# One joint inverse root a step on GpSimd in the channel mix, and unread products on TensorE ahead of its waits

## The diff under test

In the channel mix the two powers of a step, that of sequence s and that of the router for sequence s - 3, become one operation over [128, 2, 4] numbers, with joint tiles for their inputs and results and one semaphore. VectorE writes its two variances into the halves of a joint tile. The attention keeps two operations. A new helper, keep_clock, issues n products of a tile of ones (bf16, 128 x 512) into a bank whose contents are overwritten before they are read. TensorE gets such products: in the time mix ahead of the last two projections (12 and 24), in the channel mix ahead of the first transpose (22) and the first product (10), in each experts block ahead of the first two tiles (20 and 5), and in the attention ahead of the first transpose (44), of some parts of sequences 1 and 2 (12, 5, 5) and of the last two outputs (3 and 3).

```diff
--- before.py
+++ after.py
@@ -95,6 +95,14 @@
                 part(s - lag, (s - lag) % 2, (s - lag) // 2)
 
 
+def keep_clock(pe, m, bank, n):
+
+
+    ones = m.ones_b[:].unsqueeze(1).to_broadcast([P, T4, P])
+    for _ in range(n):
+        pe.matmul(bank[:].rearrange("p (j c) -> p j c", c=P), m.ones_b[:], ones, start=True, stop=True, skip_group_check=True)
+
+
 def tile_blocks(t):
 
     return T4 if t < BIG else T4 // 2
@@ -170,7 +178,7 @@
         self.tile_landed = sb("tile_landed", [1, XTILES], I32)
         self.zeros = sb("zeros", [P, SEQ])
         self.filler = sb("filler_rows", [P, ROWS // P, ROWW])
-        self.half = sb("minus_half", [P, T4])
+        self.half = sb("minus_half", [P, 2, T4])
         self.banks = [ctx.enter_context(nc.psum_tensor(f"bank{b}", [P, 512], FP32)) for b in range(8)]
 
         self.carrier = ctx.enter_context(nc.semaphore("carrier"))
@@ -288,7 +296,7 @@
                 pool.wait_ge(var_ready, i + 1)
                 if past(i, 2):
                     pool.wait_ge(normed, i - 1)
-                pool.tensor_tensor(rs[b][:], rv[b][:], m.half[:], ALU.pow).then_inc(rstd_ready, 1)
+                pool.tensor_tensor(rs[b][:], rv[b][:], m.half[:, 0, :], ALU.pow).then_inc(rstd_ready, 1)
                 pool.wait_ge(rstd_ready, i + 1)
                 pool.tensor_tensor(nb[b][:], nm[b][:], rs[b][:], ALU.mult).then_inc(shift_ready, 1)
 
@@ -453,6 +461,8 @@
                 pe.matmul(psR[:], W["r"], xm[b][:], start=True, stop=True).then_inc(kvr_done, 1)
 
             def project(i, b, h):
+                if isinstance(i, int) and i >= SEQS - 2:
+                    keep_clock(pe, m, m.banks[7], (12, 24)[i - (SEQS - 2)])
                 pe.wait_ge(y_ready, i + 1)
                 pe.wait_ge(x_ready, i + 1)
                 if past(i, 2):
@@ -474,8 +484,6 @@
         TMG, TMB, CPREV, CNEXT = range(4)
         st = [sb(f"stats{b}", [P, T4, 6]) for b in range(2)]
         mv = [sb(f"mean_var{b}", [P, T4, 2]) for b in range(2)]
-        rv = [sb(f"var_eps{b}", [P, T4]) for b in range(2)]
-        rs = [sb(f"rstd{b}", [P, T4]) for b in range(2)]
         nm = [sb(f"minus_mean{b}", [P, T4]) for b in range(2)]
         nb = [sb(f"minus_mean_rstd{b}", [P, T4]) for b in range(2)]
         nt = [sb(f"normed{b}", [P, T4, P]) for b in range(2)]
@@ -489,14 +497,15 @@
         psT, psF, psKV, psG, psX = m.banks[0], m.banks[1:3], m.banks[3], m.banks[4], m.banks[5]
 
         coef_a = sem("coef_a")
-        stats_step, var_ready, rstd_ready = sem("stats_step"), sem("var_ready"), sem("rstd_ready")
+        stats_step, var_ready = sem("stats_step"), sem("var_ready")
         shift_ready = sem("shift_ready")
         normed, transposed, scaled = sem("normed"), sem("transposed"), sem("scaled")
         mixed_prev, mixed = sem("mixed_prev"), sem("mixed")
         fk_done, relu_done, k_ready = sem("fk_done"), sem("relu_done"), sem("k_ready")
         gate_done, x_done, down_done, tanh_ready, gated, summed, x_updated = sem("gate_done"), sem("x_done"), sem("down_done"), sem("tanh_ready"), sem("gated"), sem("summed"), sem("x_updated")
         stored = sem("stored")
-        route = Route(m, xs, sem, sb, x_updated, m.banks[6], m.banks[7])
+        joint = Joint(sb, sem)
+        route = Route(m, xs, sem, sb, x_updated, m.banks[6], m.banks[7], joint)
         block = ctx.enter_context(nc.Block())
         WR = m.wa[:, 4 * P:5 * P]
         FK = m.wa[:, 5 * P:5 * P + HID * P]
@@ -504,15 +513,27 @@
 
         @block.gpsimd
         def _(pool):
-            def rstd(i, b, h):
-                pool.wait_ge(var_ready, i + 1)
-                if past(i, 2):
-                    pool.wait_ge(normed, i - 1)
-                pool.tensor_tensor(rs[b][:], rv[b][:], m.half[:], ALU.pow).then_inc(rstd_ready, 1)
-                pool.wait_ge(rstd_ready, i + 1)
-                pool.tensor_tensor(nb[b][:], nm[b][:], rs[b][:], ALU.mult).then_inc(shift_ready, 1)
-
-            unrolled(SEQS, (5, route.send(pool)), (3, route.rstd(pool)), (0, rstd))
+            def rstds(s):
+                b = s % 2
+                mine, routers = s < SEQS, s >= Joint.LAG
+                if mine:
+                    pool.wait_ge(var_ready, s + 1)
+                    if past(s, 2):
+                        pool.wait_ge(normed, s - 1)
+                if routers:
+                    pool.wait_ge(route.var_ready, s - Joint.LAG + 1)
+                k = slice(0 if routers else 1, 2 if mine else 1)
+                pool.tensor_tensor(joint.rs[b][:, k, :], joint.rv[b][:, k, :], m.half[:, k, :], ALU.pow).then_inc(joint.rstd_ready, 1)
+                if mine:
+                    pool.wait_ge(joint.rstd_ready, s + 1)
+                    pool.tensor_tensor(nb[b][:], nm[b][:], joint.rs[b][:, 1, :], ALU.mult).then_inc(shift_ready, 1)
+
+            send = route.send(pool)
+            for s in range(SEQS + 5):
+                if s >= 5:
+                    send(s - 5, s % 2, s // 2)
+                if s < SEQS + Joint.LAG:
+                    rstds(s)
             route.all_sent(pool)
 
         @block.vector
@@ -543,7 +564,7 @@
                 last.then_inc(stats_step, 1)
                 dve.wait_ge(stats_step, i * 2 + 2)
                 dve.tensor_scalar(nm[b][:], mv[b][:, :, 0], -1.0, None, ALU.mult)
-                dve.tensor_scalar(rv[b][:], mv[b][:, :, 1], 1.0, LN_EPS, ALU.mult, ALU.add).then_inc(var_ready, 1)
+                dve.tensor_scalar(joint.rv[b][:, 1, :], mv[b][:, :, 1], 1.0, LN_EPS, ALU.mult, ALU.add).then_inc(var_ready, 1)
 
             def mix(i, b, h):
                 dve.wait_ge(scaled, i + 1)
@@ -578,7 +599,7 @@
                 if past(i, 2):
                     act.wait_ge(transposed, i - 1)
                 for j in range(T4):
-                    last = act.activation(nt[b][:, j, :], XP[:, i * T4 + j, :], ACT.Identity, bias=nb[b][:, j:j + 1], scale=rs[b][:, j:j + 1])
+                    last = act.activation(nt[b][:, j, :], XP[:, i * T4 + j, :], ACT.Identity, bias=nb[b][:, j:j + 1], scale=joint.rs[b][:, 1, j:j + 1])
                 last.then_inc(normed, 1)
 
             def affine(i, b, h):
@@ -621,6 +642,8 @@
         @block.tensor
         def _(pe):
             def transpose(i, b, h):
+                if i == 0:
+                    keep_clock(pe, m, m.banks[7], 22)
                 pe.wait_ge(normed, i + 1)
                 if past(i, 1):
                     pe.wait_ge(scaled, i)
@@ -630,6 +653,8 @@
 
             def up(chunks):
                 def part(i, b, h):
+                    if i == 0 and chunks[0] == 0:
+                        keep_clock(pe, m, m.banks[7], 10)
                     pe.wait_ge(mixed, i + 1)
                     for c in chunks:
                         if past(i, 1) or c > 1:
@@ -688,15 +713,28 @@
     return part
 
 
+class Joint:
+
+
+    LAG = 3
+
+    def __init__(self, sb, sem):
+        self.rv = [sb(f"both_var_eps{b}", [P, 2, T4]) for b in range(2)]
+        self.rs = [sb(f"both_rstd{b}", [P, 2, T4]) for b in range(2)]
+        self.rstd_ready = sem("both_rstd_ready")
+
+
 class Route:
 
 
-    def __init__(self, m, xs, sem, sb, x_updated, psT, psLC):
-        self.m, self.xs, self.x_updated = m, xs, x_updated
+    def __init__(self, m, xs, sem, sb, x_updated, psT, psLC, joint=None):
+        self.m, self.xs, self.x_updated, self.joint = m, xs, x_updated, joint
         self.st = sb("r_stats", [P, T4, 6])
         self.mv = [sb(f"r_mean_var{b}", [P, T4, 2]) for b in range(2)]
-        self.rv = sb("r_var_eps", [P, T4])
-        self.rs = [sb(f"r_rstd{b}", [P, T4]) for b in range(2)]
+        if joint is None:
+            self.rv = sb("r_var_eps", [P, T4])
+            self.rs = [sb(f"r_rstd{b}", [P, T4]) for b in range(2)]
+            self.rstd_ready = sem("r_rstd_ready")
         self.nt = [sb(f"r_normed{b}", [P, T4, ROWW]) for b in range(ROW_BUFS)]
         self.xf = sb("r_x_fm", [P, SEQ])
         self.mx = sb("max", [P, T4])
@@ -720,7 +758,7 @@
         self.psL = psLC[:, 0:T4 * E].rearrange("p (j e) -> p j e", e=E)
 
         self.psC = psLC[:, T4 * E:(2 * T4 + 1) * E].rearrange("p (j e) -> p j e", e=E)
-        self.stats_step, self.var_ready, self.rstd_ready = sem("r_stats_step"), sem("r_var_ready"), sem("r_rstd_ready")
+        self.stats_step, self.var_ready = sem("r_stats_step"), sem("r_var_ready")
         self.normed, self.transposed, self.x_ready, self.logits_done = (
             sem("r_normed"), sem("r_transposed"), sem("r_x_ready"), sem("r_logits_done"))
         self.step = sem("r_step")
@@ -734,7 +772,7 @@
     def rstd(self, pool):
         def part(i, b, h):
             pool.wait_ge(self.var_ready, i + 1)
-            pool.tensor_tensor(self.rs[b][:], self.rv[:], self.m.half[:], ALU.pow).then_inc(self.rstd_ready, 1)
+            pool.tensor_tensor(self.rs[b][:], self.rv[:], self.m.half[:, 0, :], ALU.pow).then_inc(self.rstd_ready, 1)
         return part
 
     def send(self, pool):
@@ -765,20 +803,32 @@
```

(32 more changed lines are left out.)

## What the kernel has to compute

```python
x = x + _L0_attn_a_ref(_layernorm(x), ...)   # time mix (a scan), then channel mix
x = x + _L0_ffn_ref(_layernorm(x), ...)      # 8 experts, top 2 of each token
x = x + _L0_attn_b_ref(_layernorm(x), ...)   # linear attention, 16 heads
x = x + _L0_ffn_ref(_layernorm(x), ...)      # the same experts again

def _channel_mix_block(x, time_mix, combined_mix, Fk, Fv, Fr):
    xm = _mix(x, time_mix, combined_mix)
    k = jnp.square(jax.nn.relu(xm @ Fk.T))
    kv = k @ Fv.T
    return jax.nn.sigmoid(xm @ Fr.T) * kv

def _ln(x, g, b):
    m = jnp.mean(x, axis=-1, keepdims=True)
    v = jnp.var(x, axis=-1, keepdims=True)
    return (x - m) * jax.lax.rsqrt(v + LN_EPS) * g + b
```

## The kernel as it stood

| | us |
|---|---|
| median of 3 executions | 1520.07 (1516.06 to 1522.26) |
| the profiled execution | 1516.02, its span 1514.2 |
| TensorE busy | 1228.0 (81%) |
| VectorE busy | 1102.0 (73%) |
| GpSimd busy | 900.4 (59%) |
| ScalarE busy | 792.4 (52%) |

### Its profile

How to read it: one execution, slowest core, us unless ns; L and a number is a source line. 1 busy time by engine, 2 the same in 40 slices (tenths; PEclk the granted TensorE clock), 3 DMA queues, 4 the chain that set the end, 5 groups by cost and what they waited for, 6 DMA issues and landing times. The chain is left out here.

```text
span 1514.2 us, 28049 instructions
## 1 busy us (share of the span) xinstructions
PE 1228.0 (81%) x7612; PEld 997.8 (66%) x7612; DVE 1102.0 (73%) x3322; ACT 792.4 (52%) x1259; POOL 900.4 (59%) x718
## 2 busy tenths in 40 slices
PE   2665659888828999999897389999729999999894
PEld 1433336666626888888887156666518888888884
DVE  4999958788755677667886349998746666767883
ACT  4655547666504444445553289999415444445552
POOL 3666415888862666765556306777744676666574
PEclk9779869999958999999999589999759999999997
DMA  5000001222235666667886202222246666668783
GB/s 155 1 0 0 1 0 40 62 64 63 64 117 150 147 143 144 145 143 172 194 201 126 63 15 73 84 72 64 65 150 150 142 142 141 144 139 186 193 209 68
DMA packets 140444, 160.18 MB, mean 106 GB/s; under 512 B 28338, under 2 KB 103346, under 8 KB 140340
## 3 DMA queue, kind: packets, MB, share of 16 engines
q1 hardware_dynamic: 90820, 121.81, 27.5%
q0 software_dynamic: 49088, 35.95, 16.0%
q10 hardware_dynamic: 432, 1.20, 0.2%
HBM read 109.73 MB, written 49.17 MB: 105 GB/s over the span
## 5 line engine op out<-in xcount | busy, mean ns | idle before, releaser
L1145 ACT ACTIVATE experts_gelu<-bank,experts_b_bg 128x512 f32<-128x512 f32 (+1 forms) x376 | 217.7, 584 | 371.7 <-PE bank L1088 370.9
L1065 POOL DMA_INDIRECT residual_rows<-experts_y_tm,experts_places x142 | 231.4, 1630 | 159.1 <-DMA residual_rows<-experts_y_tm,experts_places 61.3
L1065 POOL DMA_INDIRECT out<-experts_y_tm,experts_places x142 | 230.9, 1626 | 158.7 <-DMA out<-experts_y_tm,experts_places 54.2
L1086 PE MATMUL bank<-experts_x_high,experts_w_up_high 128*128 128x512 f32 (+1 forms) x752 | 273.9, 364 | 3.4 <-DVE experts_hidden L1177 2.9
L1113 PE MATMUL bank<-experts_w_down,experts_hidden 128*128 128x128 f32 x2272 | 268.9, 275 | 1.5 <-issue 1.5
L1113 PEld LDWEIGHTS bank<-experts_w_down,experts_hidden 128*128 128x128 f32 x2272 | 264.8, 192 | 5.9 <-issue 1.9
L1087 PE MATMUL bank<-experts_x_low,experts_w_up_high 128*128 128x512 f32 (+1 forms) x752 | 256.8, 341 | 0.0
L1088 PE MATMUL bank<-experts_x_high,experts_w_up_low 128*128 128x512 f32 (+1 forms) x752 | 256.0, 340 | 0.0
L1177 DVE SCALAR_TENSOR_TENSOR experts_hidden<-bank,experts_b_bg,experts_gelu 128x512 f32<-128x512 f32 (+1 forms) x376 | 223.1, 617 | 42.7 <-ACT experts_gelu L1145 35.8
L1086 PEld LDWEIGHTS bank<-experts_x_high,experts_w_up_high 128*128 128x128 f32 x752 | 142.7, 190 | 22.4 <-issue 4.6
L1088 PEld LDWEIGHTS bank<-experts_x_high,experts_w_up_low 128*128 128x128 f32 x752 | 142.1, 189 | 18.1
(11 more groups left out here) (297 smaller groups left out, 2365.1 us busy)
## 6 DMA issues: line engine op xcount, KB each, us to landing
experts_w_up<-in_moe_up SPq DMA_DIRECT2D x94, 512.0 KB
experts_w_down<-in_moe_down SPq DMA_DIRECT2D x94, 320.0 KB, 3.0
experts_x_tm<-expert_rows_in SPq DMA_DIRECT2D x48, 264.0 KB, 4.0
experts_x_tm<-expert_rows_in SPq DMA_DIRECT2D x46, 132.0 KB, 4.0
expert_rows_in<-filler_rows SPq DMA_DIRECT2D x18, 264.0 KB, 2.3
residual<-in_x SPq DMA_DIRECT2D x16, 256.0 KB, 2.9
residual_rows<-residual SPq DMA_DIRECT2D x16, 256.0 KB, 2.3
residual<-residual_rows SPq DMA_DIRECT2D x16, 256.0 KB, 3.2
```

The costliest lines, as they stand in the source:

```text
L1065: pool.indirect_dma_start(res, bass.IndirectOffsetOnAxis(ap=ids[q][:, j:j + 1], axis=0), yt[q][:, j, :], None, compute_op=ALU.add).then_in ...
L1086: pe.matmul(out, lh, rh, start=True, stop=False)
L1145: act.activation(gl[c % 2][:, 0:n * P], psG[c % 2][:, 0:n * P], ACT.Gelu, bias=bu[b][:, HID + c:HID + c + 1]).then_inc(gelu_done, 1)
```

## Expected

GpSimd was taken to set the channel mix's pace; 8 us from the joint power and 10 us from TensorE's clock sum to 18 us, so 1502 us, range 1491 to 1513.

## Measured

Faster: a run takes 1.1% less time than it did.

| | before | after |
|---|---|---|
| median | 1521.16 us (1516.06 to 1528.3, 4 runs) | 1503.55 us (1497.31 to 1507.72, 4 runs) |
| ratio | | 0.9885, 95% interval 0.9853 to 0.9916 |
| span of the profiled execution | 1514.2 us | 1502.3 us |

What follows compares the result with a forecast made beforehand.

Steps and rivals of the forecast that it cites:

- GpSimd sets the pace of the channel mix: Steady channel mix: GpSimd busy 9.90 of 12 us; eight transfers, two powers and a multiplication make a step of about 12.3 us.
- The joint power at 1.2 us: Channel mix, GpSimd: one power over twice the numbers, mostly fixed cost, takes 1.2 us instead of two of about 1.0 us each.
- VectorE takes part of the gain back: Channel mix: VectorE's router normalization waits for the power; its loop is hardly shorter than 11.4 us, so 8 of 11 us count.
- The saving of 0.8 us a step over 14 steps: Channel mix: the joint power frees some 0.8 us a step, over about 14 steps 11 us.
- The clock: right as a sum of 10 us: TensorE at the starts of blocks: unread products raise the clock ahead of the real work, together worth 10 us.
- The end of the time mix was to give 2 us: Last projections of the time mix: unread products raise TensorE's clock there, worth about 2 us.
- The experts were to give 4 us: Start of both experts blocks: some 3 us from the clock, less 1 us where products hold up first transposes; twice, 4 us.
- The attention was to give 2 us in all: Attention's start and end: unread products raise TensorE's clock, worth about 2 us together.
- The other side: Joint power takes 2 us, freeing nothing; late products start blocks 1 to 2 us later: about 1522 us; chance of slower 0.03.

## Afterwards

### Why the prediction was right in its time, and where its terms were off

The forecast of 1502 us against a measured 1503.55 us rested on two effects, and both are there: the channel mix's step got shorter because GpSimd has less to do, and the unread products raised TensorE's clock at the starts of blocks. The main cause of the 17.6 us is these two together, in nearly equal parts as far as the intervals tell. The joint power alone gave a ratio of 0.995 (0.9933 to 0.9967), 7.6 us; the products alone 0.9952 (0.9929 to 0.9974), 7.3 us; the whole change 0.9885 (0.9853 to 0.9916). That the sum came so close is luck in part: the terms for the channel mix and for the clock are each made of parts that missed in both directions.

**GpSimd sets the pace of the channel mix: right, with the step mis-sized.** The forecast took 12.3 us a step; its own terms, eight transfers of 1.02 us with 0.29 us of issue each, two powers and a multiplication, add up to 13.2. The start of the router's power repeats every 13.42 us before the change, and the joint power's every 12.84 us after it. Before the change there is no slack on GpSimd between two of them, only about 0.3 us of issue ahead of most transfers; after it the power starts 0.14 us behind the last transfer instead of 0.03, of which more below. GpSimd in the kernel before, through the powers and the multiplication to the first transfer of the step:

```profile
324.48 1.04 POOL L737 TENSOR_TENSOR cmix_r_rstd<-cmix_r_var_eps,minus_half 128x4 f32<-128x4 f32 x1
325.50 1.00 POOL L511 TENSOR_TENSOR cmix_rstd<-cmix_var_eps,minus_half 128x4 f32<-128x4 f32 x1
326.58 0.81 POOL L513 TENSOR_TENSOR cmix_minus_mean_rstd<-cmix_minus_mean,cmix_rstd 128x4 f32<-128x4 f32 x1
327.55 1.48 POOL L747 DMA_INDIRECT expert_rows_in<-cmix_r_normed,cmix_slot_lists  x1 [0.17 <-issue]
329.33 0.96 POOL L747 DMA_INDIRECT expert_rows_in<-cmix_r_normed,cmix_slot_lists  x1 [0.30 <-issue]
```

The same part of a step after the change:

```profile
318.51 1.67 POOL L526 TENSOR_TENSOR cmix_both_rstd<-cmix_both_var_eps,minus_half 128x8 f32<-128x8 f32 x1
320.26 0.20 POOL L529 TENSOR_TENSOR cmix_minus_mean_rstd<-cmix_minus_mean,cmix_both_rstd 128x4 f32<-128x4 f32 x1
321.02 1.03 POOL L785 DMA_INDIRECT expert_rows_in<-cmix_r_normed,cmix_slot_lists  x1 [0.56 <-issue]
322.36 1.26 POOL L785 DMA_INDIRECT expert_rows_in<-cmix_r_normed,cmix_slot_lists  x1 [0.30 <-issue]
```

**The joint power at 1.2 us: wrong.** It was estimated from additions and multiplications, as mostly fixed cost. The multiplication's 0.66 us were no price of its own: they were the mean of 12 steps of 0.81 us, in which it was held up, and 4 of 0.20. The joint power takes 1.67 us, against 1.03 for one of half the size, so four more numbers cost 0.64 us. Joining the two saves 0.37 us a step, not 0.8. With the joint tiles and the semaphore kept and only the operation split in two, the step was 13.21 us, longer by that 0.37, and the channel mix's sends stretched over 200.8 us instead of 195.6 (about 1 us of it from two steps that took 13.70 and 14.04 us).

**VectorE takes part of the gain back: right in kind, wrong in size.** The forecast let 3 of 11 us go that way, with a loop of VectorE hardly shorter than 11.4 us. An addition on VectorE that made its list 0.46 us longer lengthened the step from 12.84 to 13.11 us, and all of the 13.11 us were then set by VectorE; without the addition its loop through the power needs 12.65 us, GpSimd's own list 12.73. Of the step of 12.84 us 0.11 are a wait of GpSimd's power for VectorE's variance (the profile names it, at 0.15 us with the gap that was there before, in the run with the power split in two), which took 0.36 us beside a transfer that GpSimd was working on and 0.17 us where it started as the transfer ended. Over the 12 steps that got shorter that is 1.3 us, not 3. Why the variance takes longer there wasn't tried.

**The saving of 0.8 us a step over 14 steps: wrong in both numbers.** The step shortened by 0.58 us, in 12 steps. The one power for two saved 0.35 to 0.37 us and a multiplication that nobody had counted 0.60; a longer issue gap with the first two transfers behind it took 0.26 back and the wait for the variance 0.11. First to last send of the channel mix fell by 6.7 us (6.9 with the joint power alone), where the forecast counted 8.

**The clock: right as a sum of 10 us, wrong in its parts.** In the traces the products give 11 to 12 us in all: 2.4 at the start of the channel mix (36.2 us from its first transposes to its first send before, 33.8 with the products alone), 7.5 at the start of the attention, 0.6 in its later part, 0.2 up to the first down products of the first experts block, and up to those of the second 1.4 in the changed kernel and 0.4 with the products alone. With the products alone the median was 9.6 us below that of the kernel before (7.3 us by the ratio). The forecast's parts were these:

- The end of the time mix was to give 2 us and gave none in the profiled execution of the changed kernel. Its last projection did start and end earlier, and the next block began 0.99 us earlier on VectorE. But the 22 unread products ahead of the first transposes took 6.87 us from 204.00 us on, and the first normalized tile, ready at 209.64 us, had to wait for them: the transposes started at 210.71 us, against 210.67 before. This part varies from execution to execution: in the five other traces with the same products at that place the transposes started between 208.8 and 211.1 us (209.5 with the products alone), twice without being held up, so the term lies between 1.9 us gained and 0.4 lost, with 0.5 us gained in the mean of the six.
- The experts were to give 4 us and gave 1.6, or 0.6 with the products alone. Between their first transposes and their first down products both blocks fell from 14.5 to 14.7 us to 13.3, but in the first block the 20 products, 7.27 us long, stood in front of a tile that was due by then (the first transposes came 12.0 us after the last send, against 10.7 before), so that its first down products came only 0.2 us earlier, counted from the last send.
- The attention was to give 2 us in all and gave 8. Only the first ramp had been seen there. The larger part lies behind it: before the change the clock fell again, to 0.77 in the window from 18 to 24 us into the block and, 36 us into it, after waits for ScalarE and VectorE, to 0.50 for about 10 us of dense work. The 12, 5 and 5 products in those waits are worth 4.7 us by themselves: without the 44 ahead of the first transposes the stretch to the first send took 56.6 us, against 61.3 before the change. The 44 by themselves gave nothing in the one execution without the others (61.2 us), in which they ended 2.07 us ahead of the first tile.

TensorE in the attention of the kernel before, in that later fall. A group of eight real products, 1.16 us long at the full clock, takes up to 2.08:

```profile
886.49 1.96 PE L1428 MATMUL bank<-attn_x_fm,attention_weights 128*128 128x512 f32 x4 [1.02 <-ACT attn_hidden_qk L1376]
...
890.76 0.47 PE L1440 MATMUL bank<-_bias_rows_high_over_low,attn_ones_rounded 2*128 2x512 f32 x1 [1.88 <-DVE attn_q_k_tm L1302]
891.16 1.87 PE L1442 MATMUL bank<-attention_weights,attn_hidden_qk 128*128 128x128 f32 x8
...
893.67 2.08 PE L1442 MATMUL bank<-attention_weights,attn_hidden_qk 128*128 128x128 f32 x8
```

Of a kernel whose pieces of work are shorter than the waits for their data the Trainium skill, page "TensorE: Matmul & The Clock Gate", section "HAM oscillation — how this bites in real kernels", says that the clock goes down in each wait and the next piece starts slow. Here the trace agrees in part: shortly behind the wait of 1.88 us the granted clock was 0.50 (893 to 899 us), but behind the wait of 1.02 us ahead of it four products still took 1.96 us, as at the full clock. The page's way out is to order the work without gaps or to make its pieces larger, where this change fills the gaps with products that nobody reads.

**The other side.** The forecast named 1522 us for the case that two costs eat the gain: a power that costs by its numbers, and products that end later than the tile they wait beside. Both costs turned out real, and both were partial: 0.64 us for four more numbers, and about 1 us of hold-up at the start of the channel mix (in four of the six traces with the products there) and at the first experts block.

### What to carry to other kernels

Joining two small operations is worth the fixed part alone, so take that part from two sizes of the same operation: here a power over 4 numbers a partition took 1.03 us and over 8 1.67, which leaves 0.4 us a pair. Look at what a small operation runs beside before its mean is taken for its price: the multiplication that was no longer held gave 0.60 us a step, more than the joined power. Look for a fallen TensorE clock in windows of 6 us behind short waits inside a block and not only at its start; 22 unread products in such waits gave 4.7 us without the 44 ahead of the block, and the 44 without them 0.1. How many to put ahead of a wait of varying length can't be tuned exactly: too many hold up the real work (about 1 us at the start of the channel mix), and a group that ended 2.07 us early had lost its effect.

### What the runs showed of the hardware beyond what was expected

A small operation of GpSimd can wait for VectorE without the profile's naming it. In the kernel before, the multiplication over [128, 4] takes 0.80 to 0.82 us in 12 of its 16 steps; after the change it always takes 0.20. Before, it starts at 326.58 us, at the same moment as an operation of VectorE with two inputs in SBUF, which lasts until 327.33; the multiplication ends at 327.39. It is so in all 12 steps (340.00 us for both, in the line below and in GpSimd's timeline). In an early step of the same trace, at 233.29 us, only a normalization of VectorE with one such input ran beside it, and it took 0.20 us. After the change the multiplication starts at 320.26 us, 0.04 us behind a normalization of VectorE that has one such input, and isn't held. VectorE before the change:

```profile
326.58 0.75 DVE L550 SCALAR_TENSOR_TENSOR cmix_x_mixed<-cmix_x_fm,cmix_coefficients,cmix_x_mixed 128x512 f32<-128x512 f32 x1
...
340.00 0.75 DVE L550 SCALAR_TENSOR_TENSOR cmix_x_mixed<-cmix_x_fm,cmix_coefficients,cmix_x_mixed 128x512 f32<-128x512 f32 x1
```

VectorE after it:

```profile
320.22 1.11 DVE L830 TENSOR_SCALAR cmix_r_normed<-residual,cmix_r_mean_var,cmix_both_rstd 128x128 f32<-128x128 f32 x4 [0.78 <-POOL cmix_both_rstd L526]
```

The Trainium skill, page "SBUF — State Buffer", section "Who interferes with whom", says that an operation of VectorE with two inputs in SBUF contends with one of GpSimd that reads SBUF, and that the ports they share are an exclusive lock. The durations agree, 0.80 us with such a neighbour and 0.20 without; that the ports are the cause wasn't tried by itself. The times add up to the 0.21 us a step that the joint arrangement kept even with its power split: 0.60 us less in the multiplication, of which 0.26 us came back between it and the third transfer (an issue gap of 0.56 against 0.17 us, with shorter first and longer second transfer) and 0.12 us in the wait ahead of the power. What moved the multiplication off VectorE's two-input operation is the order of the starts: before the change VectorE's normalization was released by the router's power alone and ran during the second power, after it the normalization and the multiplication are released by the same power.

The other direction shows too: VectorE's variance of [128, 4] takes 0.17 us by itself and 0.36 us where it starts 0.57 us into one of GpSimd's indirect transfers, and it then ends 0.03 us ahead of the transfer's end. Before the change it started 0.45 us into such a transfer and took 0.17 us; once it started 0.66 us into one (336.30 us), took 0.27 us and ended 0.03 us ahead of the transfer's end as well. What holds it in the later part of a transfer stays open.

The clock's behaviour differed between executions of the same 44 products ahead of the attention: behind gaps of 1.42 and 1.77 us the next four products of 512 columns took 1.98 us, as at the full clock; behind a gap of 0.66 us they took 2.93 and behind 2.07 us 3.78. What decides it stays open.
